# Attention and tensor-train layer on 8 cores: matmuls of 64 rows in two lanes, early PSUM copies, folded biases

## The diff under test

Scores: K lies in two copies, a k/v head of each pair in partitions 0 to 63, the other in 64 to 127. One unit is one key block of both heads: two 64-row matmuls at rows 0 and 64 of the array, into two banks, and one exponential over both. The exponentials go to two rings, of 8 and of 24 slots of 512, since the products with v are still made head by head. K is brought into this form by a transposing DMA instead of TensorE and VectorE.

Dense products: in 64-row mode a job runs first its 8 lower halves (rows 0 to 63 of the array), then its 8 upper halves (64 to 127), while another job's halves run in the other lane ("d"). In 128-row mode a job may also take full products ("f"). The planner picks, and counts each change of mode.

Results of Wo (with the bias added) and of ffn are copied from PSUM to SBUF at once; statistics and residual sums read SBUF.

Biases: feature 1023 of the normalised rows is set to 1, the last weight row is subtracted from all others (the rows sum to zero), and the bias takes the place of the last row. The q, k, v columns are reordered so that k and v come first. The score bound is computed on all 128 partitions, without a matmul. The planner's priorities are new, and a wait that an earlier wait of the same engine covers is left out.

```diff
-E_SLOTS = 10
+EA_SLOTS = 8
+EB_SLOTS = 24
 def all_units():
...
-        for j in range(4):
-            for idx in range(0, len(blocks), 2):
-                out.append((g, j, idx // 2, blocks[idx:idx + 2]))
+    return [(g, H, idx, blk) for g in range(NTILES) for H in range(2) for idx, blk in enumerate(key_blocks(g))]
...
-PE_MM, PE_TR, PE_AV = 215, 55, 30
+PE_MM, PE_FULL, PE_AV, PE_SWITCH = 228, 216, 36, 100
+AV_GROUP = 6
...
+            def dense(part, rows, at):
...
+                mm = t.matmul(f32_of(job), src[rows, m * 128:(m + 1) * 128],
+                              w[rows, m * width + nb * 512:m * width + (nb + 1) * 512],
+                              start=start, stop=stop, tile_position=(at, 0))
...
             for ev in order["PE"]:
+                if name == "d":
+                    _, lower, upper, handed = ev
+                    if lower:
+                        dense(lower, slice(0, 64), 0)
+                    if upper:
+                        if unmet(p_lo, handed):
+                            t.wait_ge(p_lo, handed)
+                        dense(upper, slice(64, 128), 64)
+                elif name == "f":
+                    dense(ev[1], slice(0, 128), 0)
...
-                        t.matmul(o, r128[:], bqkvb[:, nb * 512:(nb + 1) * 512], start=True, stop=False)
...
                 elif name == "s":
...
-                    for n, blk in enumerate(blocks):
-                        mm = t.matmul(ps[:, o + 512 * n:o + 512 * n + 512], ktv[:, j, kv_slot(g, blk)],
-                                      qt[g % QT_BUFS][:, 4 * H * 128:(4 * H + 4) * 128], start=True, stop=True)
+                    for b in range(2):
+                        rows = slice(64 * b, 64 * b + 64)
+                        mm = t.matmul(ps[:, o + 512 * b:o + 512 * b + 512], ktv[rows, H, kv_slot(g, blk)],
+                                      qt[g % QT_BUFS][rows, 4 * H * 128:(4 * H + 4) * 128],
+                                      start=True, stop=True, tile_position=(64 * b, 0))
...
+                if name == "sub":
...
+                        v.tensor_tensor(out=part, in0=part,
+                                        in1=bass.AP(wlast, (nb + 2) % 3 * 512, [[1536, rows], [0, n], [1, 512]]),
+                                        op=ALU.subtract).then_inc(v_sub, 1)
...
+                elif name == "we":
...
+                    v.tensor_tensor(out=x1f[g % X1_BUFS][:, cs], in0=f32_of(("wo", g, nb)), in1=bob[:, cs],
+                                    op=ALU.add).then_inc(v_we, 1)
...
+                elif name == "fe":
...
+                    v.tensor_copy(out=fo[:, 512 * nb:512 * nb + 512], in_=f32_of(("ffn", g, nb))).then_inc(v_fe, 1)
...
+                elif what == "ktd":
+                    s.dma_start_transpose(out=ktv[:, :, kv_slot(g, i)],
+                                          in_=rot[g % 2][:, 1024:1280]).then_inc(s_qt[g % QT_BUFS], 16)
```

More of the change, by code:

```diff
@@ L39, in all_units, with all_products, e_slot, e_readers @@
 def all_units():
[L42 to L48 removed]
+    return [(g, H, idx, blk) for g in range(NTILES) for H in range(2) for idx, blk in enumerate(key_blocks(g))]
 UNITS = all_units()
 UNITS_BEFORE = [sum(1 for x in UNITS if x[0] < g) for g in range(NTILES + 1)]
[L53 to L58 removed]
+def all_products():
+    return [(g, 2 * H + b, idx, blk, UNITS_BEFORE[g] + H * (g % NT + 1) + idx) for g in range(NTILES)
+            for H in range(2) for b in range(2) for idx, blk in enumerate(key_blocks(g))]
+AVS = all_products()
+AVS_BEFORE = [sum(1 for x in AVS if x[0] < g) for g in range(NTILES + 1)]
+AV_OF = {(x[4], x[1] % 2): n for n, x in enumerate(AVS)}
+PHASE_LAST = {(x[0], x[1]): n for n, x in enumerate(AVS)}
+def e_slot(u, b):
+    return 512 * (u % EA_SLOTS if b == 0 else EA_SLOTS + u % EB_SLOTS)
+def e_readers(u):
+    return [AV_OF[u - n, b] for b, n in ((0, EA_SLOTS), (1, EB_SLOTS)) if u >= n]
+PE_MM, PE_FULL, PE_AV, PE_SWITCH = 228, 216, 36, 100
+AV_GROUP = 6
 SEEN = 130
[L60 removed]
+DMA_TR = 3300
 def plan(knobs=None):
[L66 removed]
+    kn = dict(q=0.0, w=1.8, f=2.6, lazy=1, look=500)
     kn.update(knobs or {})
@@ L86, in old @@
         return (name, g) + rest if g >= 0 else None
-    G = NTILES
-    side = {
[L90 to L129, removed]
-    }
@@ L138, in plan @@
     e_next = 0
-    banks = {b: (None, 0.0) for b in range(8)}
     free_at = {b: 0.0 for b in range(8)}
@@ L149, in pool_banks, with take @@
         return [4, 5, 6, 7] + ([2, 3] if a % NT < SINGLE_UNTIL or a >= NTILES else [])
-    def take(job, choice, t):
+    def take(job, choice):
         for b in choice:
@@ L161, in give @@
             free_at[b] = t
[L163 to L172, removed]
-        a_tile = UNITS[s_next][0] if s_next < n_units else NTILES
[L174 to L179, removed]
-        free = [b for b in pool_banks(a_tile) if free_at[b] is not None and free_at[b] <= t]
[L182 to L215, removed]
-            if (free_at[2 * pair] is not None and free_at[2 * pair + 1] is not None and free_at[2 * pair] <= t
-                    and free_at[2 * pair + 1] <= t and ready(("qtd", g), ("ktc", g), ("cb", g))
-                    and s_next - a_next < E_SLOTS):
-                out.append((s_pos + kn["s"] - kn["sboost"], "s", pair))
-        if a_next < n_units:
-            g, j, idx, blocks = UNITS[a_next]
-            ok = ready(("e", a_next), ("rot", g, 2))
-            if idx == 0:
-                ok = ok and ready(("mask", g, j)) and free
-            if ok:
-                out.append((v_pos + kn["a"] - (.05 if idx else 0.), "av", a_next))
-        return out
@@ L229, in plan @@
-    s_pair = [1]
+    pos = {"qkv": 0, "wo": 0, "ffn": 0}
+    kt_next, s_next, a_next = 0, 0, 0
+    n_units, n_avs = len(UNITS), len(AVS)
+    releases = {"rot": lambda g, nb: [("qkv", g, nb)] if nb else [],
+                "we": lambda g, nb: [("wo", g, nb)], "fe": lambda g, nb: [("ffn", g, nb)],
+                "norm": lambda g, j: [("av", g, j)], "bmax": lambda g: [("kt", g)]}
+    kv_left = {}
+    s_pair = 1
+    mode, group = 64, 0
+    lo, hi, waiting, lowers = None, None, [], 0
+    av_held = [None]
@@ new lines, in job_inputs, with ready, next_job @@
+    def job_inputs(what, g, nb):
+        if what == "qkv":
+            return (("xtd", g), ("sub", nb))
+        if what == "wo":
+            return (("ctd", g), old("yo", g - X1_BUFS), old("we", g - 1, nb))
+        return (("x1d", g), old("x2", g - 1))
+    def ready(t, *keys):
+        v = at(*keys)
+        return v is not None and v <= t
+    def next_job(t, free):
+        best = None
+        if len(free) < (1 if av_held[0] is not None else 2):
+            return None
+        for what, n_half, off in (("qkv", 3, kn["q"]), ("wo", 2, kn["w"]), ("ffn", 2, kn["f"])):
+            n = pos[what]
+            if n >= NTILES * n_half:
+                continue
+            g, nb = divmod(n, n_half)
+            if ready(t, *job_inputs(what, g, nb)):
+                prio = g + off + nb / n_half - (0.3 if nb else 0)
+                if best is None or prio < best[0]:
+                    best = (prio, (what, g, nb))
+        return best[1] if best else None
@@ new lines, in backlog, with soon @@
+    def backlog(t, free, lo, job):
+        room = len(free) - (0 if av_held[0] is not None else 1)
+        n = 0
+        for what, n_half in (("qkv", 3), ("wo", 2), ("ffn", 2)):
+            g, nb = divmod(pos[what], n_half)
+            while nb < n_half and g < NTILES and ready(t, *job_inputs(what, g, nb)):
+                n, nb = n + 1, nb + 1
+        return (lo is not None) + min(n, room)
+    def soon(t):
+        for what, n_half in (("qkv", 3), ("wo", 2), ("ffn", 2)):
+            g, nb = divmod(pos[what], n_half)
+            if g < NTILES and ready(t + kn["look"], *job_inputs(what, g, nb)):
+                break
+        else:
+            return False
+        return (any(free_at[b] is not None for b in (4, 5, 6, 7))
+                or any(job in done for job in held if job[0] in ("qkv", "wo", "ffn")))
@@ new lines, in av_run, with free_now @@
+    def av_run(t, most):
+        n, seen_free = a_next, None
+        while n < n_avs and n - a_next < most:
+            g, j, idx, blk, u = AVS[n]
+            if not ready(t, ("e", u), ("vc", g)):
+                break
+            if idx == 0:
+                if not ready(t, ("mask", g, j)) or (n > a_next) or not free_now(t):
+                    break
+            n += 1
+        return n - a_next
+    def free_now(t):
+        a_tile = UNITS[s_next][0] if s_next < n_units else NTILES
+        free = [b for b in pool_banks(a_tile) if free_at[b] is not None and free_at[b] <= t]
+        free.sort(key=lambda b: (b < 4, free_at[b]))
+        return free
@@ L230, in plan @@
     for nb in range(3):
-        done["wq", nb] = 18000.0 + 8000.0 * nb
-    for g in range(min(X_BUFS, NTILES)):
-        done["x", g] = 5000.0 if g == 0 else 19000.0 + 3000.0 * g
+        done["wqd", nb] = 18000.0 + 8000.0 * nb
```

(224 more changed lines are left out.)

867 lines of the change are left out of this document (458 added, 409 removed).

## The program it belongs to

```python
# per core: x is 2 x 2048 x 1024; 16 query heads, 4 key/value heads of 64
def attn(x):
    q, k, v = x @ Wq + bq, x @ Wk + bk, x @ Wv + bv
    q, k = rotary(q), rotary(k)
    s = q @ k.T / 8, causal; ctx = softmax(s) @ v      # a k/v head serves 4 query heads
    return ctx @ Wo + bo
def ffn(x):                                            # W_real, W_imag 512 x 512 from G1, G2
    xr, xi = split(x, 2)
    return concat([xr @ Wr.T - xi @ Wi.T + br, xr @ Wi.T + xi @ Wr.T + bi])
x = x + layernorm(attn(layernorm(x)))
x = x + layernorm(ffn(layernorm(x)))                   # layernorm without weights
```

## The kernel as it stood

| | before |
|---|---|
| median of 3 runs | 1004.54 us (1003.66 to 1004.79) |
| profiled execution, its own time | 1000.81 us |
| its span, slowest core | 999.2 us (cores 995.1 to 999.2) |
| TensorE busy | 876.0 us (88%) |
| ScalarE busy | 648.2 us (65%) |
| VectorE busy | 521.5 us (52%) |
| GpSimd busy | 503.6 us (50%) |
| granted TensorE clock, mean per core | 0.972 to 0.979 |

### One profiled run, no edit

How to read it: one execution, slowest core, us unless ns; L and a number is a source line. 1 busy time by engine, 2 the same in 40 slices (tenths; PEclk the granted TensorE clock), 3 DMA queues, 4 the chain that set the end, 5 groups by cost and what they waited for, 6 DMA issues and landing times.

```text
span 999.2 us, 25861 instructions; the slowest of 8 cores (995.1 to 999.2 us)
## 1 busy us (share of the span) xinstructions
PE 876.0 (88%) x7744; PEld 445.8 (45%) x7744; DVE 521.5 (52%) x1199; ACT 648.2 (65%) x713; POOL 503.6 (50%) x883
## 2 busy tenths in 40 slices
PE   1369888999999999999998998999999999998862
PEld 1124443445445554555553444444445555554430
DVE  4338666555555445434557777555655444433222
ACT  2024255567687888988973345767777788998940
POOL 9356676455644545344366686556544544332211
PEclk9879899999999999999999999999999999999996
DMA  9953433233323323231234443343234232120111
GB/s 188 165 93 75 96 94 90 69 80 78 80 78 84 65 55 75 65 65 44 65 65 93 119 86 102 81 95 86 69 66 80 65 60 49 33 54 12 44 32 31
DMA packets 149890, 75.64 MB, mean 76 GB/s; under 512 B 136640, under 2 KB 139872, under 8 KB 149760
## 3 DMA queue, kind: packets, MB, share of 16 engines
q1 hardware_dynamic: 144912, 67.79, 29.3%
q0 software_dynamic: 4848, 6.21, 4.3%
HBM read 29.85 MB, written 16.78 MB: 47 GB/s over the span
## 4 chain that ended last, share of the span: by engine, by line
PE 66%; DVE 8%; issue 8%; DMA 6%; POOL 6%; ACT 4%; DVEq 1%; POOLq 0%; SPq 0%; ACTq 0%
PE s_ps L613 18%; PE dn_ps L542 11%; PE dn_ps L561 11%; PE dn_ps L592 10%; PE dn_ps L631 10%; ACT e_s L832 4%; DMA xt_s<-xb 3%; PE dn_ps L539 2%; DVE x1f L766 1%; PE dn_ps L558 1%; PE dn_ps L589 1%; DMA xf<-x 1%; DMA x1t<-x1b 1%; DVE st L754 1%; DVE st L774 1%
## 5 line engine op out<-in xcount | busy, mean ns | idle before, releaser
L832 ACT ACTIVATE e_s<-s_ps,cbias 128x1024 bf16<-128x1024 f32 (+1 forms) x576 | 592.8, 1064 | 225.3 <-PE s_ps L613 212.4
L613 PE MATMUL s_ps<-qt_s,kt_s 128*128 128x512 bf16 x1088 | 325.2, 379 | 25.4 <-ACT e_s L832 20.7
L631 PEld LDWEIGHTS dn_ps<-v_s,e_s 128*128 128x128 bf16 x4328 | 188.9, 98 | 131.6 <-issue 47.4
L631 PE MATMUL dn_ps<-v_s,e_s 128*128 128x65 bf16 x4328 | 208.2, 193 | 14.6 <-POOL e_s L902 7.6
L542 PE MATMUL dn_ps<-wqkv_s,xt_s 128*128 128x512 bf16 x712 | 209.8, 385 | 0.0
L613 PEld LDWEIGHTS s_ps<-qt_s,kt_s 128*128 128x128 bf16 x1088 | 84.1, 97 | 131.4 <-issue 102.3
L561 PE MATMUL dn_ps<-wffn_s,x1t 128*128 128x512 bf16 x504 | 135.9, 395 | 0.0
L902 POOL TENSOR_SCALAR_AFFINE_SELECT e_s<-e_s 128x512 bf16<-128x512 bf16 x128 | 82.0, 641 | 90.8 <-ACT e_s L832 90.8
L592 PE MATMUL dn_ps<-wo_s,ctxt 128*128 128x512 bf16 x480 | 118.8, 383 | 0.0
L702 DVE BATCH_NORM_STATS2 st<-dn_ps 128x6 f32<-128x512 f32 x63 | 44.0, 698 | 140.3 <-PE dn_ps L561 140.1
L895 POOL TENSOR_TENSOR rot<-pa,pb 128x256 bf16<-128x256 f32 (+1 forms) x96 | 70.3, 733 | 45.0 <-DVE pb L694 43.3
(11 more groups left out here) (105 smaller groups left out, 816.0 us busy)
## 6 DMA issues: line engine op xcount, KB each, us to landing
xf<-x SPq DMA_DIRECT2D x32, 512.0 KB, 3.8
y<-x1f SPq DMA_DIRECT2D x32, 512.0 KB, 2.6
wqkv_s<-wqkv POOLq DMA_DIRECT2D x6, 512.0 KB, 26.5
wo_s<-wo POOLq DMA_DIRECT2D x2, 1024.0 KB, 38.7
xt_s<-xb SPq DMA_TRANSPOSE x32, 3.2
qt_s<-rot SPq DMA_TRANSPOSE x32, 3.1
ctxt<-ctxs SPq DMA_TRANSPOSE x32, 3.1
x1t<-x1b SPq DMA_TRANSPOSE x32, 3.1
```

The costliest lines, as they stand in the source:

```text
L613: mm = t.matmul(ps[:, o + 512 * n:o + 512 * n + 512], ktv[:, j, kv_slot(g, blk)], qt[g % QT_BUFS][:, 4 * H * 128:(4 * H + 4) * 128], start ...
L631: mm = t.matmul(ps[:, o + h * 65:o + (h + 1) * 65], esb[:, es + (4 * n + h) * 128:es + (4 * n + h + 1) * 128], vsb[:, at:at + 65], start=( ...
L832: a.activation(out=esb[:, es:es + w], in_=ps[:, o:o + w], func=AF.Exp, scale=0.125, bias=cbias[g % 2][:, 0:1]).then_inc(a_e, 1)
```

## Measured

The edit cost 13.4% of the run time.

| | before | after |
|---|---|---|
| median | 1004.66 us (4 runs) | 1138.9 us (4 runs) |
| ratio, 95% interval | | 1.134 (1.132 to 1.136) |
| profiled execution, its own time | 1000.81 us | 1136.46 us |
| TensorE busy | 876.0 | 897.6 |
| ScalarE busy | 648.2 | 630.8 |

The kernel became 13% slower, where 14% faster was forecast. One of the four runs after (1155.24 us) fell in a slower state, with one die at a lower clock; the ratio is of the others, whose median is 1137.88 us.

What follows compares the result with a forecast made beforehand. TensorE was taken to bound the middle of the span, with other engines next. Stages from 100 to 900 us sum to 681 us for 800, plus 95 first and 94 last: 870. Predicted 868 us, range 820 to 930.

Steps and rivals of the forecast that it cites:

- other engines come next: TensorE's 19% fall is not all collected: ScalarE limits stages at 400 and 800 to about 92 us, VectorE rises in others.
- The strongest rival: In dense products, the two lanes do not run together: 385 us more, near 1,260 us; any slower result got 0.06.
- TensorE was forecast at 710 us busy: Whole kernel: paired score products take 117 us off TensorE, dropped bias products 48 us; from 876 to about 710, by 19%.
- 1792 full products: Dense products: the halves, two per product but in two lanes, should take what 1792 full products take.
- some microseconds: On TensorE, changes between 64 and 128 rows give back some microseconds of its fall to about 710 us.
- The first 100 us: Start of the kernel: hangs on loads, the norm chain and a weight subtraction new on VectorE; 95 us.
- The 128 copies out of PSUM: VectorE, stages with few key blocks: 128 copies of about 0.65 us, 83 us, less some 20 us of K copies.
- the exponentials: On ScalarE they stay: 544 of 1024 elements at 1.11 us are 605 us, where they took 597.

Runs made afterwards that it cites:

- the second trace of the changed kernel: The changed kernel run once more with nothing altered, on the chip of the two runs beside it; 1139.17 us, ratio 1.132 to the kernel before.

## Review

### Why the prediction was wrong

The main cause of the slowdown is one detail of the change: GpSimd's three wide operations per tile (the normalised rows in front of q, k, v, those in front of the ffn, and the output) now subtract the mean first, where before they multiplied and added, or added a negated mean. Each takes 3.7 to 3.8 us where it took 1.1 to 1.2. With the adding form put back, the changed kernel took 986.9 us instead of 1138.9, although VectorE got 128 small operations more for it. With the subtracting form put into the kernel before, that one took 1163.76 us instead of 1006.39; two waits that had to move with it cost 5.7 us at most. The two differences, 152 and 157 us, are alike.

- **The step that failed: "other engines come next", counted for ScalarE and VectorE alone.** The forecast gave GpSimd, 503.6 us busy before, no term at all. It rose to 732.8 us. Two of its three wide operations stand in the norm chain (power, normalised rows, transposing DMA, then the dense products), and all three stand in one queue with the masks and the rotary operations. So 96 times 2.6 us, 252 us, cost 152 us although the engine was idle a third of the time. TensorE's waits for the rows in front of the ffn were 13.2 us before, 44.3 in the changed kernel and 21.5 with the adding form; those for masks 7.6, 26.1 and 4.8.
- **The orders made it worse.** The order of every engine is fixed by a planner that took the operations as 1.2 us. With the planner told 3.8 us, and the slow operations kept, the kernel took 1051.3 us: another order takes back 88 us of the 152.
- **The forecast had no term for the clock.** It fell from 0.97 to about 0.87, a mix of the full 2.4 GHz with more time at the lower level of 1.2 GHz and, on two cores of one trace, stretches at 0.81. With the adding form it came back to 0.920 to 0.945 with all lanes in use; in the kernel before with the subtracting form it fell to 0.94 without any lane. So about 60% of the fall goes with the slow operations and the waits that they bring. The rest stays with the adding form, and also when all dense products are full ones; what in the new kernel causes it isn't shown. About 60 of the 152 us were paid in this way: TensorE's busy time for the same products in the same order was 879 to 898 us on the eight cores, and 817 to 829 with the adding form.
- **The strongest rival, that the two lanes do not run at the same time, was wrong.** Pairs start within 0.02 us of each other and follow at 0.215 us, as forecast.
- **TensorE was forecast at 710 us busy.** With the adding form it was 827. The forecast took the dense work as 1792 full products; the order holds 1990 steps in lane mode, of which 1550 fill both lanes, and 22 full products. 2012 less 1792, 220 steps of 0.215 us, are 47 us. The forecast had "some microseconds" for changes of mode. There are 415, and by estimate each costs 0.10 us: in the trace with the adding form a score pair to the next product with v took 0.32 us (median of 94), where it was 0.215, and a product with v to the next score pair 0.125 (88), where it was 0.029. That makes 42 us. The last 28 us are of the size of the lower clock, 0.93 for 0.97. From 100 to 900 us TensorE was still 86 to 95 us busy of each 100, more than ScalarE in every stage, so ScalarE didn't take over as the limit. With the adding form and all dense products made as full 128-row ones the kernel took 999.37 us instead of 986.9, so the dense lanes bring about 1%.
- **The first 100 us were forecast at 95**, with the new weight subtraction on VectorE among what they hang on. It didn't cost its own length but its place: it stood in VectorE's queue behind x tile 2, whose load had been moved behind the first transposes. The first product began at 56 us instead of 32. With x tiles 2 to 4 loaded at the start again, on top of the adding form, the kernel took 961.13 us, 26 less.
- The 128 copies out of PSUM (0.69 us each, forecast 0.65) and the exponentials (1.115 us each, forecast 1.11) cost what was said; the exponentials overlap a little, so they are 576 us together and not 605.

What is left is 961 us against the 868 forecast (its stages add up to 870). Half-filled lanes, changes of mode and the clock are of that size by the estimates above; none of them was taken away alone.

### What to carry to other kernels

When a diff rewrites an operation in an algebraically equal form, treat it as a new operation with an unknown price, whatever engine it is on and however idle that engine is. Where orders are fixed by a planner, one wrong length in its table can cost on every queue: compare the table with the profile's mean lengths before anything else. A saving counted in full products needs a count of how many lane steps are really filled.

### What the runs showed of the hardware that was not expected

- On GpSimd a tensor-scalar operation over 128 x 1024 with a subtraction first took 3.71 to 3.84 us; with an addition or a multiplication first, 1.11 to 1.24 us, with one or two scalar operands, bf16 or f32 out, 1023 or 1024 columns. Whether a subtraction as the second step is slow as well wasn't tried. The tensor-tensor subtractions of 128 x 256 there took 0.84 us before and 0.85 to 0.95 after, over 3 ns per column like the slow form; no addition of that size stands beside them, so whether subtraction costs more there too stays open.
- TensorE's mean clock fell from 0.97 to about 0.87 with a busy share of 79%. In the kernel before with the subtracting form, also 79% busy, it was 0.94. So the busy share alone doesn't tell the clock. The stretches at 1.2 GHz between 100 and 900 us show more (lowest and highest of the eight cores):

| | stretches | us in all |
|---|---|---|
| kernel before | 1 to 4 | 3 to 14 |
| before, subtracting form | 19 to 22 | 79 to 89 |
| changed kernel | 25 to 30 | 181 to 215 |
| changed, adding form | 7 to 11 | 68 to 98 |
| the same, dense products in full | 11 to 14 | 92 to 98 |

The slow operations bring about 20 more stretches to either kernel, and in the new kernel a stretch is about twice as long. Why it is longer isn't shown; it isn't the dense lanes. One such stretch in the second trace of the changed kernel (the columns are those of the stages above): TensorE is idle for half of a window, then the clock is 0.50, and it is back at 1.00 after windows with TensorE busy throughout.

```profile
105.00:110.00 5.00, 2.64 (x22) 1.23 (x22) 3.51 (x9) 3.38 (x6) 4.70 (x8) 0.65 0.68 102
110.00:115.00 5.00, 4.12 (x15) 1.66 (x16) 0.34 (x2) 1.58 (x4) 4.71 (x3) 0.50 0.25 46
115.00:120.00 5.00, 5.00 (x45) 2.71 (x42) 2.00 (x9) 2.23 (x2) 1.78 (x3) 0.82 0.27 52
120.00:125.00 5.00, 5.00 (x45) 2.40 (x44) 3.08 (x7) 3.34 (x3) 1.75 (x4) 1.00 0.27 52
```
